# Spectrum fold reordered on VectorE, with loads in halves and the exchanged row by DMA

## The edit

The blocks of the spectrum are folded in the order 1, 0, 2, 3. Every block is loaded in two halves with a semaphore each, and the first half of block 1 in two pieces. Row 512 is written into block 0 by two DMA transfers issued from ScalarE's queue once the sums over block 0 are made, in place of one early load into `wrow` and two copies by ScalarE. The single-column copies of GpSimd are gone: VectorE makes the sines with a wrong column 0 and then writes that column with a small operation (`ve_nyquist`). ScalarE's squares are taken from `gX` (scaled back) and stand apart from the `gX` conversions, some of them later. The last half of block 3 is folded and converted in two pieces of 512 columns, and TensorE waits for the second piece ahead of bank 4 of its last step.

```diff
@@ -26,6 +26,7 @@
 WS = 256.0
 TINY = 1e-36
 NSLOT = 10
+BLOCKS = (1, 0, 2, 3)
 
 
 NORMS = [(1, 0), (1, 1), (1, 2), (1, 3), (2, 0), (2, 1), (1, 4), (1, 5)]
@@ -86,15 +87,13 @@
         m_exp = sem("m_exp")
         m_act = sem("m_act")
...
         m_gs = sem("m_gs")
         m_gx = sem("m_gx")
@@ -212,8 +211,6 @@
         sc, sbias, R2, R3 = tensors(S0, ["sc", "sbias", "R2", "R3"], 1024, F32)
 
         with contextlib.ExitStack() as S1:
-            wrow, = tensors(S1, ["wrow"], 4096, F32)
-        with contextlib.ExitStack() as S1:
             gX1, gY1 = tensors(S1, ["gX1", "gY1"], 4096, F32R)
         wMX, wMY = tensors(S0, ["wMX", "wMY"], 8192, F16)
 
@@ -241,6 +238,12 @@
 
         def bank(i):
             return ps_all[:, 512 * i:512 * (i + 1)]
+
+        def fold_half(t, n, h):
+            return wst[t][:, 2048 * n + 1024 * h:2048 * n + 1024 * (h + 1)]
+
+        def sum_count(t, n):
+            return 2 * BLOCKS.index(t) + n + 2
 
         def wqsrc(j):
 
@@ -301,27 +304,36 @@
                          d_tab[512 * y:512 * (y + 1), :].rearrange("(t p) a -> p t a", p=128)
                          ).then_inc(m_dtab[y], 16)
 
-        def sy_spectrum(sy, t):
-            for n in range(2):
-                sy.dma_start(wst[t][:, 2048 * n:2048 * (n + 1)],
-                             d_wf[128 * t:128 * (t + 1), 2048 * n:2048 * (n + 1)]
-                             ).then_inc(m_dw[t], 16)
+        def sy_spectrum(sy, t, n):
+            sy.dma_start(wst[t][:, 2048 * n:2048 * (n + 1)],
+                         d_wf[128 * t:128 * (t + 1), 2048 * n:2048 * (n + 1)]
+                         ).then_inc(m_dw[t, n], 16)
+
+        def sy_spectrum_first(sy, t):
+            for c, done in ((0, m_dfirst), (512, m_dw[t, 0])):
+                sy.dma_start(
+                    wst[t][:, 0:2048].rearrange("p (h c) -> p h c", h=2)[:, :, c:c + 512],
+                    d_wf[128 * t:128 * (t + 1), 0:2048].rearrange(
+                        "p (h c) -> p h c", h=2)[:, :, c:c + 512]).then_inc(done, 16)
 
         @block.sync
         def _(sy):
-            sy.dma_start(wst[0][:, 0:2048], d_wf[0:128, 0:2048]).then_inc(m_dw[0], 16)
-            sy.dma_start(wst[0][:, 2048:4096], d_wf[0:128, 2048:4096]).then_inc(m_dim, 16)
+            sy_spectrum_first(sy, 1)
+            sy_spectrum(sy, 1, 1)
+            sy_spectrum(sy, 0, 0)
             sy_table(sy, 0)
-            for t in range(1, 4):
-                sy_spectrum(sy, t)
-                if t == 1:
-                    sy_table(sy, 1)
+            sy_spectrum(sy, 0, 1)
+            sy_table(sy, 1)
+            for t in range(2, 4):
+                for n in range(2):
+                    sy_spectrum(sy, t, n)
             sy.dma_start(smask[:, :], d_mask.ap()).then_inc(m_dsm, 16)
             sy.wait_ge(m_tu, 2)
             sy.wait_ge(m_tv, 2)
             for g in range(2):
                 sy_load(sy, g)
             sy.wait_ge(m_u, 8)
+            sy.wait_ge(m_gq, 4)
             sy_wq(sy, 0, wqA, 0)
             for g in range(2, 4):
                 sy_load(sy, g)
@@ -455,19 +467,7 @@
             gp.memset(s_ones[:, :], 1.0).then_inc(m_ones, 1)
             gp.memset(sexp[:, 0:1], -0.5).then_inc(m_exp, 1)
             gp.memset(sexp[:, 1:2], 0.5).then_inc(m_exp, 1)
-            for t in range(4):
-                w = wst[t]
-                gp.wait_ge(m_fs, t + 2)
-                gp.tensor_scalar(fold[:, 1024:1025], fold[:, 512:513], 1.0, None,
-                                 op0=ALU.mult).then_inc(m_pt, 1)
-                gp.tensor_scalar(fold[:, 1536:1537], fold[:, 0:1], 1.0, None,
-                                 op0=ALU.mult).then_inc(m_pt, 1)
-                gp.wait_ge(m_fd, t + 2)
-                gp.tensor_scalar(w[:, 0:1], w[:, 2048:2049], 1.0, None,
-                                 op0=ALU.mult).then_inc(m_pt, 1)
-                gp.tensor_scalar(w[:, 512:513], w[:, 2560:2561], 1.0, None,
-                                 op0=ALU.mult).then_inc(m_pt, 1)
-            gp.wait_ge(m_gy, 8)
+            gp.wait_ge(m_gy, 9)
             gp.wait_ge(m_dbias, 16)
             gp.tensor_scalar(sbias[:, :], sbias[:, :], 0.5, None,
                              op0=ALU.mult).then_inc(m_bh, 1)
@@ -692,13 +692,16 @@
             for y in range(2):
                 pe.wait_ge(m_tu, y + 1)
                 pe.wait_ge(m_tv, y + 1)
-                for m in range(2):
+                for pos in range(2):
                     for n in range(2):
-                        step = 2 * m + n
-                        r0 = 2 * n + m
+                        step = 2 * pos + n
+                        r0 = 2 * n + BLOCKS[2 * y + pos] % 2
                         pe.wait_ge(m_gx, 4 * y + step + 1)
                         pe.wait_ge(m_gy, 4 * y + step + 1)
                         for b in range(8):
+                            if y and step == 3 and b == 4:
+                                pe.wait_ge(m_gx, 9)
+                                pe.wait_ge(m_gy, 9)
                             if y and step == 0:
                                 pe.wait_ge(m_ux, b + 1)
                                 pe.wait_ge(m_uy, b + 1)
@@ -711,12 +714,12 @@
                                 last.then_inc(m_u, 1)
 
             for at in range(4):
-                if at == 0:
-                    pe.wait_ge(m_uy, 12)
                 if at >= 2:
                     pe.wait_ge(m_vt, 2 * (at - 1))
                 for n, x, y in ((0, 0, 0), (2, 0, 1), (1, 1, 0), (3, 1, 1)):
                     b = bank(4 * (at % 2) + n)
+                    if at == 0 and n in (0, 2):
+                        pe.wait_ge(m_uy, 9 + n)
                     if at == 0 and n == 1:
                         pe.wait_ge(m_ux, 16)
                         pe.wait_ge(m_uy, 16)
@@ -918,31 +921,46 @@
                               ps_S[rows, :].rearrange("p (f c) -> p f c", c=64),
                               AF.Copy, scale=ROOT / SPH).then_inc(m_su, 1)
 
-        def sc_table(se, y):
+        def sc_table(se, y, v):
             se.wait_ge(m_dtab[y], 16)
             t3 = tst[:, 4096 * y:4096 * (y + 1)].rearrange("p (t v a) -> p t v a", v=2, a=512)
-            for v, (dst, by, sem_t) in enumerate(((tU, 1.0 / (32.0 * SPL), m_tu),
-                                                  (tV, 1.0 / 4096.0, m_tv))):
-                se.activation(dst[:, 2048 * y:2048 * (y + 1)].rearrange("p (t a) -> p t a", a=512),
-                              t3[:, :, v, :], AF.Copy, scale=by).then_inc(sem_t, 1)
+            dst, by, sem_t = ((tU, 1.0 / (32.0 * SPL), m_tu), (tV, 1.0 / 4096.0, m_tv))[v]
+            se.activation(dst[:, 2048 * y:2048 * (y + 1)].rearrange("p (t a) -> p t a", a=512),
+                          t3[:, :, v, :], AF.Copy, scale=by).then_inc(sem_t, 1)
+
+        def sc_row(se, n):
+            se.wait_ge(m_fs, sum_count(0, n))
+            se.dma_start(wst[0][0:1, 2048 * n:2048 * (n + 1)],
+                         d_wf[512:513, 2048 * n:2048 * (n + 1)]).then_inc(m_row[n], 16)
 
         def sc_spectrum(se, t, n):
-            i = 2 * t + n
-            se.wait_ge((m_gc, m_gs)[n], 2 * (t + 1))
+            se.wait_ge((m_gc, m_gs)[n], 3 * BLOCKS.index(t) + 3)
             r0 = 2 * n + t % 2
             se.activation(gX[t // 2][:, 1024 * r0:1024 * (r0 + 1)],
                           gf[:, 1024 * n:1024 * (n + 1)], AF.Copy,
                           scale=SPL - 1.0).then_inc(m_gx, 1)
+
+        def sc_spectrum_last(se, y):
+            se.wait_ge(m_gs, 12 + 2 * y)
+            c0 = 3072 + 512 * y
+            se.activation(gX[1][:, c0:c0 + 512], gf[:, 1024 + 512 * y:1536 + 512 * y], AF.Copy,
+                          scale=SPL - 1.0).then_inc(m_gx, 1)
+
+        def sc_spectrum_square(se, t, n):
+            i = 2 * BLOCKS.index(t) + n
+            r0 = 2 * n + t % 2
+            se.wait_ge(m_gx, i + 2 if i == 7 else i + 1)
             if i:
                 se.wait_ge(m_gq, i)
-            se.activation(vc[:, :], gf[:, 1024 * n:1024 * (n + 1)], AF.Square,
+            se.activation(vc[:, :], gX[t // 2][:, 1024 * r0:1024 * (r0 + 1)].bitcast(F32),
+                          AF.Square, scale=1.0 / (SPL - 1.0),
                           accum_out=gq[:, i:i + 1]).then_inc(m_gq, 1)
 
         def sc_first(se, i):
             x, b = i // 8, i % 8
             se.wait_ge(m_u, i + 1)
             if i == 8:
-                se.wait_ge(m_gs, 8)
+                se.wait_ge(m_gs, 14)
             se.activation(uX[x][:, 512 * b:512 * (b + 1)], bank(b), AF.Copy,
                           scale=SPL - 1.0).then_inc(m_ux, 1)
 
@@ -990,30 +1008,36 @@
         def _(se):
             se.preload_act_table(AF.Square).then_inc(m_act, 1)
             se.wait_ge(m_act, 1)
-            se.dma_start(wrow[0:1, :], d_wf[512:513, :]).then_inc(m_drow, 16)
-            se.wait_ge(m_drow, 16)
-            for n in range(2):
-                se.wait_ge(m_fs, n + 1)
-                se.copy(wst[0][0:1, 2048 * n:2048 * (n + 1)],
```

(212 more changed lines are left out.)

## The program it belongs to

```python
def _L0_ffn_ref(x, w_freq_real, w_freq_imag, bias):
    w = jax.lax.complex(w_freq_real, w_freq_imag)
    x_freq = jnp.fft.fft(x, axis=-1)
    y_freq = jnp.einsum('bnd,do->bno', x_freq, w)
    y = jnp.real(jnp.fft.ifft(y_freq, axis=-1))
    return y + bias

def _L0_attn_ref(hidden_states, queries_weight):     # 16 heads of 64
    q = (hidden_states @ queries_weight).reshape(B, N, H, hd).transpose(0, 2, 1, 3)
    xh = hidden_states.reshape(B, N, H, hd)
    k = xh.transpose(0, 2, 3, 1)
    v = xh.transpose(0, 2, 1, 3)
    pre_attn = jnp.tril(jnp.einsum('bhnd,bhdm->bhnm', q, k))
    attn = jnp.einsum('bhnm,bhmd->bhnd', pre_attn, v)
    return attn.transpose(0, 2, 1, 3).reshape(B, N, D)

x = x + 0.5 * _L0_ffn_ref(_layernorm(x), w_freq_real, w_freq_imag, bias)
x = x + _L0_attn_ref(_layernorm(x), queries_weight)
x = x + 0.5 * _L0_ffn_ref(_layernorm(x), w_freq_real, w_freq_imag, bias)
```

## Baseline

| what | value |
|---|---|
| median of 3 runs | 896.39 us (895.74, 896.39 and 1015.24) |
| profiled execution | 895.89 us, span of its slowest core 894.4 us |
| spans of the cores | 892.6 to 894.4 us, granted TensorE clock 0.995 to 0.998 |
| busy share of the span | TensorE 96%, VectorE 86%, ScalarE 40%, GpSimd 31% |

### Profiler output for the unedited kernel

The page is one execution under the profiler, slowest core; times in us unless marked ns, Lnnn a source line. Parts: engine busy times, 40 slices in busy tenths (PEclk is TensorE's granted clock), DMA queues, the critical chain, the costliest instruction groups (busy, mean ns, idle before and its releaser), DMA issues.

```text
span 894.4 us, 21438 instructions; the slowest of 8 cores (892.6 to 894.4 us)
## 1 busy us (share of the span) xinstructions
PE 856.0 (96%) x7943; PEld 560.7 (63%) x7943; DVE 766.3 (86%) x981; ACT 356.8 (40%) x421; POOL 280.7 (31%) x328
## 2 busy tenths in 40 slices
PE   0889999999999999999999999999999999999998
PEld 0668456665757575756667575757566665767754
DVE  3988998898988989797988888897979898878884
ACT  4676765642433242433424333424333242424320
POOL 1225614342333141423333232414233342311321
PEclk9989999999999999999999999999999999999999
DMA  8857756525638382736465473928364645531614
GB/s 258 271 156 151 204 110 151 93 51 105 133 76 161 71 155 61 145 80 128 81 123 110 81 158 71 166 49 149 84 128 85 122 98 95 96 71 31 137 49 141
DMA packets 214119, 104.74 MB, mean 117 GB/s; under 512 B 201217, under 2 KB 201601, under 8 KB 212993
## 3 DMA queue, kind: packets, MB, share of 16 engines
q1 hardware_dynamic: 214016, 103.37, 54.0%
q10 hardware_dynamic: 2, 0.02, 0.0%
HBM read 36.26 MB, written 16.78 MB: 59 GB/s over the span
## 4 chain that ended last, share of the span: by engine, by line
PE 78%; DVE 8%; issue 5%; ACT 3%; DMA 3%; POOL 1%; SPq 0%; DVEq 0%; ACTq 0%; POOLq 0%
PE ps_D L567 43%; PE ps_D L614 22%; PE ps_Q L682 3%; PE ps_Q L671 3%; PE ps_P L636 3%; DMA wst<-wf 2%; PE ps_S L651 2%; DVE bnst L1122 1%; DMA R<-x 1%; PE ps_all L706 1%; PE ps_Q L636 1%; DVE R L1153 1%; PE ps_all L708 1%; PE ps_D L581 1%; ACT nb L870 1%
## 5 line engine op out<-in xcount | busy, mean ns | idle before, releaser
L451 POOL TENSOR_TENSOR R<-R,sbias 128x1024 f32<-128x1024 f32 x64 | 157.9, 2467 | 239.9 <-DVE sp L1184 118.1
L567 PE MATMUL ps_D<-wMX,pT 128*128 128x512 f16 x976 | 230.9, 379 | 0.5 <-DVE R L1153 0.5
L567 PE MATMUL ps_D<-wMY,pT 128*128 128x512 f16 x976 | 230.6, 379 | 0.0
L567 PEld LDWEIGHTS ps_D<-wMY,pT 128*128 128x128 f16 x976 | 95.5, 98 | 115.1
L567 PEld LDWEIGHTS ps_D<-wMX,pT 128*128 128x128 f16 x976 | 90.6, 98 | 101.0 <-issue 1.9
L614 PE MATMUL ps_D<-qT,wQX 128*128 128x256 f16 x1024 | 132.9, 273 | 0.0
L614 PE MATMUL ps_D<-qT,wQY 128*128 128x256 f16 x1024 | 132.7, 273 | 0.0
L1122 DVE BATCH_NORM_STATS2 bnst<-R 128x6 f32<-128x512 f32 x188 | 121.5, 679 | 4.5 <-DMA R<-x 1.5
L902 ACT ACTIVATE sp<-sc 128x1024 f16<-128x1024 f32 x64 | 67.6, 1057 | 141.9 <-DVE sc L1176 137.2
L1146 DVE SCALAR_TENSOR_TENSOR tk<-tk,nb 128x1024 f16<-128x1024 f16 x64 | 80.5, 1258 | 38.7 <-ACT tk L885 38.7
L420 POOL TENSOR_SCALAR rstd<-mv 128x1 f32<-128x1 f32 x94 | 23.5, 250 | 277.2 <-DVE mv L1128 275.1
(11 more groups left out here) (120 smaller groups left out, 938.9 us busy)
## 6 DMA issues: line engine op xcount, KB each, us to landing
R<-x SPq DMA_DIRECT2D x32, 512.0 KB, 6.7
out<-R SPq DMA_DIRECT2D x31, 512.0 KB, 2.9
wst<-wf SPq DMA_DIRECT2D x8, 1024.0 KB, 19.9
wqA<-wq SPq DMA_DIRECT2D x12, 512.0 KB, 8.2
tst<-tab SPq DMA_DIRECT2D x2, 1024.0 KB, 17.4
wqB<-wq SPq DMA_DIRECT2D x4, 512.0 KB, 7.5
pT<-tk SPq DMA_TRANSPOSE x65, 5.0
sbias<-bias SPq DMA_DIRECT2D x1, 512.0 KB, 15.1
```

The lines of the kernel that those rows point to most:

```text
L451: gp.tensor_tensor(r[:, :], r[:, :], sbias[:, :], op=ALU.add).then_inc(m_b[k], 1)
L567: last = pe.matmul(out[:, :], t[:, 1024 * v + 128 * kb:1024 * v + 128 * kb + 128], w[:, 1024 * kb + 512 * h:1024 * kb + 512 * (h + 1)], st ...
```

## Measured

Slower: a run takes 0.52% more time than it did.

The changed kernel takes 900.8 us (median) against 895.92 us for the kernel before on the same chip. The ratio is 1.0052, with a 95% interval of 1.0039 to 1.0066: slower by about 4.7 us.

A forecast was written before the change was run, and what follows sets the result against it. The prediction took VectorE's chain to bound the first 60 us, with TensorE waiting for it. Gains of 9 us less 1.8 us for column repairs and 5 us for stalls and load waits gave about 2 us: 894 us, range 887 to 904.

The forecast's parts named there:

- What VectorE gains in the first 60 us passes almost whole into the end: First 60 us: TensorE waits for VectorE's chain, so VectorE's gain should reach the end; the 830 us behind are untouched.
- Stalls for the row's transfers and waits for loads, 5 us together: VectorE's fold: waiting for the row's two transfers and for loads pacing it was taken to cost 5 us.
- the 8 us that the prediction gave for transfers of 6 us: VectorE's fold: if each row transfer takes 6 us, some 8 us of stalls and load waits in all.
- The way to the slower side: Both row transfers take 9 us, VectorE stands until about 37 us, the fold ends near 67 us: 904 us.
- A gain of about 9 us from waits removed and an earlier start: VectorE, first 60 us: removed waits, smaller first load and last half in two pieces together gain about 9 us.
- the waits for copies: VectorE's waits for ScalarE's row copies, claimed removed, 4.6 us.
- GpSimd's columns: VectorE's waits for GpSimd's column copies, claimed removed, 1.5 + 0.5 = 2.0 us.
- the last conversion: End of the fold: the last half in two pieces gives about 0.6 us, half of a 1.23 us operation.
- the first loads: Start of VectorE's chain: the smaller first load lets it start perhaps 2 us earlier.
- Nine column repairs at 0.2 us each: Added VectorE operations writing columns, with their waits, estimated to cost 1.8 us in all.
- About 2 us gained: Whole kernel: 9 - 1.8 - 5 = about 2 us gained, giving 894 us.

## Afterwards

### Why the prediction was wrong

The prediction was a gain of about 2 us, to 894 us. The kernel became 0.52% slower, about 4.7 us, inside the stated range of 887 to 904 us but on the other side of the kernel before. The main cause of the 0.52% is a pair of waits of about equal cost, one of which the prediction did not have. An added wait for ScalarE's squares holds SyncE, so on the slowest core the load of the bias is issued at 55.86 us and not at 43.76 us, and GpSimd, which halves the bias ahead of the first reciprocal deviations, comes to those late. With the load of the bias moved ahead of that wait the ratio fell from 1.0052 to 1.0017; with GpSimd's halving moved behind them and the load left late it fell to 1.0015. The other wait is VectorE's for the row's two transfers: with the row loaded early and copied by ScalarE the ratio was 1.0020, and with both mended 0.9987.

Point by point:

- *What VectorE gains in the first 60 us passes almost whole into the end.* This step failed. It looked at one engine. There was no gain in the fold to pass on, and the loss did not pass on as it was. On the slowest core the fold ended 2.0 us later, the drain behind it came 1.5 us later, and the first reciprocal deviation 5.2 us later, as GpSimd was standing for the bias. The signs were in the diff: squares that read `gX` instead of `gf`, the wait on `m_gq` ahead of the load of `wqA`, four squares placed late, and the bias load behind them in the same program. The kernel before had much room there on that core: its halving was done at 61.77 us and GpSimd then stood 5.23 us. A delay of 12.1 us at the issue used up that room and more.
- *The bias and the order of GpSimd's program.* They were in no term of the sum. By the Trainium skill, "PSUM — Partial Sum Buffer", section "Engine vs sequencer instructions", the queues of ScalarE, VectorE and GpSimd are strictly first in, first out. The trace agrees: the first reciprocal deviation had its statistics at 68.4 us and came only after the halving, at 72.20 us, 2.89 us behind the halving's start. With the halving moved behind it, it came at 70.00 us as soon as its statistics were there, although the bias was late.
- *Stalls for the row's transfers and waits for loads, 5 us together.* Too small. The two transfers took 5.45 and 5.59 us from issue to landing, and VectorE stood 3.35 + 4.16 = 7.5 us for them, near the 8 us that the prediction gave for transfers of 6 us and did not choose. The way to the slower side, two transfers of 9 us each, did not come either: over the eight cores they took 4.47 to 6.35 us. The Trainium skill, "DMA: Bandwidth & Descriptors", section "Anatomy of one DMA — SWDGE (gpsimd) path", puts the fixed cost of one transfer at about 2 us, for transfers issued from another engine than here; the measured 5.45 and 5.59 us for 8 KB amid the loads are 2.7 and 2.8 times that, and they decide here.
- *A gain of about 9 us from waits removed and an earlier start.* Too large. On core 6 the waits for copies (3.1 us), for GpSimd's columns (2.0 us) and for the last conversion (1.3 us) did go, but the first loads saved VectorE only 0.9 us of its 9.1 us wait and not 2 us, and 0.3 us came anew for the next piece. Up to the end of the fold VectorE's waits came to 16.1 us before and 16.2 us after: the change swapped waits.
- *Nine column repairs at 0.2 us each.* There are eight, and the price was too high: each holds VectorE for about 0.1 us or less (one starts at 15.72 us and the next operation at 15.83 us), some 0.6 us in all. Yet the fold ended 2.0 us later on that core with equal waits. The other 1.4 us lie in shorter pieces and in gaps of about 0.2 us where an operation needs the one just ahead of it (12.46 to 13.79 us for 1.14 us of pitch); that split was read from the trace and not tested.
- *About 2 us gained.* Without its 5 us for stalls and load waits the sum was a gain of 9 - 1.8 = 7.2 us. With the bias load moved and the row loaded early and copied, which takes away both waits, the fold ended only 3.1 us earlier than in the kernel before (core 1 of each), and the kernel gained 1.2 us. So that the 2 us lie near these 1.2 us is chance. The rest of the 3.1 us stayed with TensorE: it came back from a pause at a granted clock of 0.50 and was the last to finish, so the drain came only 0.8 us earlier.

### What to carry to other kernels

When a change makes an engine read another buffer, ask who reuses that buffer's memory, what wait that puts ahead of the reuse, and everything that stands behind that wait in the same program: loads that do not need it should be issued ahead of it. Follow each delayed transfer to its first reader and look at what that reader's engine does next; an operation with much slack of its own, like a halving that ends at 61.8 us and whose result is first read at 82 us, should not stand ahead of one on the path. A small transfer issued at the moment its data are needed costs its whole time to landing, so it belongs early, or in a copy by an engine that is idle.

### What the runs showed of the hardware

- The two 8 KB transfers, issued from ScalarE's queue amid SyncE's loads, landed in 5.45 and 5.59 us on the slowest core; over the eight cores the first took 4.47 to 6.35 us and the second 5.21 to 5.76 us. The earlier 16 KB load in the same traffic was issued at 2.4 us and used at 11.70 us.
- The cores differ more where the path waits for transfers. In the changed kernel VectorE's stalls for the row came to 6.4 to 8.6 us, and the halving of the bias, which waits for its load, started at 64.5 to 69.6 us. The spans of the eight cores lay within 1.8 us in the kernel before (892.6 to 894.4), within 6.9 us in the changed one (892.8 to 899.7) and within 2.2 us with the bias load moved and the row copied by ScalarE (890.8 to 893.0). As the metric takes the slowest core, such a wait costs more than its mean.
- In that last kernel TensorE was granted 0.50 on core 1 for the 4 us from 48 us on, after a pause of 2.95 us, and 0.68 for the next 4 us, and matmuls of 512 columns started 0.43 us apart in place of 0.23 us. The pause alone does not decide it: with only the row copied, core 4 stood 2.95 us at the same place of the program and came back at 1.00, and the drain came 1.26 us behind the fold and not 4.01 us.
